# VectorE's low halves of the probabilities behind the masked scores, feed-forward preparation spread over more steps, and blocks by GpSimd

**Profiler page.** How to read it: one execution, slowest core, us unless ns; L and a number is a source line. 1 busy time by engine, 2 the same in 40 slices (tenths; PEclk the granted TensorE clock), 3 DMA queues, 4 the chain that set the end, 5 groups by cost and what they waited for, 6 DMA issues and landing times. The chain is left out here.

```text
span 2436.1 us, 46282 instructions
## 1 busy us (share of the span) xinstructions
PE 2083.8 (86%) x17280; PEld 1238.5 (51%) x17280; DVE 1784.2 (73%) x3736; ACT 1379.5 (57%) x3030; POOL 1004.2 (41%) x934
## 2 busy tenths in 40 slices
PE   7576688778673689999999999999999999878998
PEld 3254455555442355555555555555556555543444
DVE  5477878888755477777777777777777777868665
ACT  3354455554643477666666676676677766643222
POOL 1056676677762333333433333333334333312221
PEclk9788889988986899999999999999999999999999
DMA  5100100100002243344434334443344333330100
GB/s 222 37 11 29 32 30 11 49 9 32 19 20 78 70 88 73 80 82 91 83 66 89 80 65 87 83 92 70 79 88 86 61 78 77 72 97 18 35 18 35
DMA packets 394816, 153.70 MB, mean 63 GB/s; under 512 B 363152, under 2 KB 374032, under 8 KB 392544
## 3 DMA queue, kind: packets, MB, share of 16 engines
q1 hardware_dynamic: 394592, 150.73, 27.1%
HBM read 48.69 MB, written 11.53 MB: 25 GB/s over the span
## 5 line engine op out<-in xcount | busy, mean ns | idle before, releaser
L1623 POOL TENSOR_TENSOR q_in_sbuf<-q_in_sbuf,sinq 128x512 f32<-128x512 f32 x128 | 228.7, 1787 | 685.3 <-ACT q_in_sbuf L1755 571.4
L1767 ACT ACTIVATE xp<-xp,nm 128x128 f32<-128x128 f32 (+3 forms) x512 | 281.3, 550 | 373.4 <-DVE nm L1848 373.4
L789 ACT ACTIVATE weights<-bank,unit 128x512 f32<-128x512 f32 x320 | 210.5, 686 | 273.6 <-PE bank L592 272.0
L1819 DVE SCALAR_TENSOR_TENSOR probs_lo<-xp,rl,probs_hi 128x128 f16<-128x128 f32 (+3 forms) x512 | 270.5, 590 | 100.5 <-ACT probs_hi L1732 100.5
L513 POOL CAST weights_hi<-weights 128x1024 f16<-128x1024 f32 (+1 forms) x192 | 212.5, 1119 | 161.3 <-ACT weights L789 144.0
L1848 DVE CUSTOM_DVE_ANT_0 xp<-bank,mask,cs 128x128 f32<-128x128 f32 (+3 forms) x512 | 250.1, 543 | 0.0
L1732 ACT ACTIVATE probs_hi<-xp,rl 128x128 f16<-128x128 f32 (+3 forms) x512 | 244.1, 549 | 0.7 <-DVE rl L1868 0.7
L1649 PE MATMUL bank<-xT_hi,wq_hi 128*128 128x512 f16 x512 | 197.1, 385 | 50.2 <-DVE yacc L1863 44.8
L1649 PE MATMUL bank<-p1T_hi,v_hi 128*128 128x128 f16 x1280 | 222.8, 220 | 0.6 <-DMA p1T_lo<-probs_lo 0.6
L1630 POOL TENSOR_TENSOR qf<-q_in_sbuf,t 128x512 f32<-128x512 f32 x160 | 205.1, 1282 | 43.4 <-POOL q_in_sbuf L1623 17.3
L1649 PE MATMUL bank<-p1T_hi,v_lo 128*128 128x128 f16 x1280 | 222.7, 220 | 0.0
(11 more groups left out here) (315 smaller groups left out, 5717.6 us busy)
## 6 DMA issues: line engine op xcount, KB each, us to landing
raw_q<-in_wq SPq DMA_DIRECT2D x8, 1024.0 KB, 5.4
raw_o<-in_wo SPq DMA_DIRECT2D x8, 1024.0 KB, 5.4
x_front<-in_x SPq DMA_DIRECT2D x4, 1024.0 KB, 5.6
q_stack<-q_hi SPq DMA_DIRECT2D x256, 16.0 KB, 1.8
xb<-in_x SPq DMA_DIRECT2D x4, 1024.0 KB, 5.3
wup<-in_wup SPq DMA_DIRECT2D x3, 1024.0 KB, 11.2
fused_scratch<-fused SPq DMA_DIRECT2D x12, 256.0 KB, 2.9
x_scratch<-xb SPq DMA_DIRECT2D x3, 1024.0 KB, 4.3
```

Source lines behind the costliest of these rows:

```text
L789: act.activation(px[:, p % 2, i, :], bank_of(("x", p, i))[:, :], ACT.Exp, scale=unit[:, 0:1]).then_inc(s_ed, 1)
L1623: pool.tensor_tensor(qs[:, i % 2, :], qs[:, i % 2, :], rope["sink" if u[0] == "k" else "sinq"][:, :], ALU.mult).then_inc(s_rot, 1)
L1767: ins = act.activation(x, x, ACT.Exp, scale=-1.0, bias=nm[:, m % 3, t:t + 1], accum_out=ls[:, m % 3, t:t + 1])
L1819: ins = dve.scalar_tensor_tensor(pr[1][:, m % 2, c], xp[:, m % 3, c], rl[:, m % 3, t:t + 1], pr[0][:, m % 2, c], ALU.mult, ALU.subtract)
```

**Starting point.**

| | value |
|---|---|
| median of 3 runs | 2440.4 us |
| profiled execution | 2437.93 us, span 2436.1 us, mean granted clock 0.942 |
| PE / DVE / ACT / POOL busy over the span | 2083.8 / 1784.2 / 1379.5 / 1004.2 us |
| 1100 to 1200 us (attention): PE / DVE / ACT / POOL busy | 94.09 / 73.71 / 70.58 / 34.40 us |
| 2100 to 2150 us (last group): PE / DVE / ACT / POOL busy | 40.04 / 40.34 / 27.24 / 15.49 us, clock 0.90 |
| 2200 to 2250 us (feed-forward, first batch): the same | 40.91 / 41.53 / 14.75 / 16.14 us, clock 0.93 |

**Computes.**

```python
def layer2(x):                       # attention; 32 heads of 128, groups of 4 share k and v
    q = rope((x @ Wq.T))             # per head
    k = rope(x @ Wkr.T) and (x @ Wdk.T) @ Wupk.T, side by side
    v = (x @ Wdk.T) @ Wupv.T
    scores = where(causal, q @ k.T / sqrt(128), -1e9)
    return (softmax(scores) @ v) @ Wo.T

def ternary(W):                      # scale * {-1, 0, 1}
    s = mean(abs(W))
    return s * clip(round(W / s), -1, 1)

def oct_linear(xp, W):               # S_OCT: signs of octonion products
    M = einsum('jik,jod->koid', S_OCT, ternary(W))
    return einsum('...id,koid->...ko', xp, M)

def layer3(x):
    gate, up = oct_linear(x, w_gate), oct_linear(x, w_up)
    return oct_linear(silu(gate) * up, w_down)

x = x + layernorm(layer2(layernorm(x)))
x = x + layernorm(layer3(layernorm(x)))
```

**Patch.** In the second attention VectorE's `probs_lo` moves from the head of a step to between the masked scores and the reciprocal of the sums. In the last group the preparation for the feed-forward is cut into smaller pieces over more steps (with the transposes two steps later). In the feed-forward GpSimd makes the blocks of two of the eight units, each block after the one before, VectorE two in place of four, ScalarE four as before; all make the gate's blocks of a column before the up's, and TensorE waits for each apart.

```diff
@@ FeedForwardStart, loads and GpSimd @@
-        if i == 12:
+        if i == 15:
             sp.wait_ge(self.s_cp, 2)
             sp.dma_start(self.xb[:, :, :], self.x2[0].rearrange("(t p) d -> p t d", p=P)).then_inc(self.s_x, 16)
-        if i in (15, 18):
-            n = (15, 18).index(i)
+        if i in (16, 20):
+            n = (16, 20).index(i)
             pool.wait_ge(self.s_ve, n + 1)
             pool.tensor_tensor(self.rs, self.ve, self.C["mhalf"][:, 0:TT], ALU.pow).then_inc(self.s_rs, 1)
-        if i == 16:
+        if i in (17, 18):
             pool.wait_ge(self.s_x, 16)
-            for t in range(TT):
+            for t in (2 * i - 34, 2 * i - 33):
...
@@ FeedForwardStart, VectorE @@
         if i == 4:
             abs_sum(0, 2)
+        if i == 5:
             abs_sum(2, 1)
         if i == 8:
             abs_sum(1, 2)
-        if i == 9:
+        if i == 10:
             dve.wait_ge(self.s_gm, 3)
...
-        if i in (10, 11):
-            ternary(i - 10)
-        if i in (14, 17):
-            if i == 17:
-                dve.wait_ge(self.s_ad, TT)
-            statistics()
-        if i == 15:
-            dve.wait_ge(self.s_cp, 2)
-            normalise(1, self.s_nd)
-        if i == 18:
-            normalise(2, self.s_xn)
+        if i in (11, 12, 13, 14):
+            ternary((i - 11) // 2, (i - 11) % 2)
+        if i in (12, 13, 14, 15):
+            statistics(i - 12, False)
+        if i in (16, 17):
+            normalise(1, (2 * i - 32, 2 * i - 31), self.s_nd)
+        if i in (18, 19):
+            statistics(2 * i - 36, True)
+            statistics(2 * i - 35, True)
+        if i == 20:
+            normalise(2, range(TT), self.s_xn)
@@ attention1 @@
-            return {NH + 3: [("t", 0), ("t", 1)], NH + 4: [("t", 2), ("t", 3)]}.get(n, [])
+            return {NH + 5: [("t", 0), ("t", 1)], NH + 6: [("t", 2), ("t", 3)]}.get(n, [])
...
                 for n in STEPS:
-                    if 0 <= n - 3 < NH:
-                        probs_lo(n - 3)
                     for u in roped(n - 1):
                         roped_lo(u)
...
                     if 0 <= n - 2 < NH:
                         masked_scores(n - 2)
+                    if 0 <= n - 3 < NH:
+                        probs_lo(n - 3)
+                    if 0 <= n - 2 < NH:
                         sum_reciprocal(n - 2)
@@ feed_forward1 @@
-        OURS = tuple(i for i in range(8) if i not in ACT_UNITS)
+        POOL_UNITS = (2, 3)
+        DVE_UNITS = (0, 1)
         def expand(eng, c, units, done):
-            for i in units:
-                for n, whole in enumerate((tg, tu)):
+            for n, whole in enumerate((tg, tu)):
+                for i in units:
...
+                blocks = Chain(pool, s_ep)
+                def block_copy(eng, dst, src, s):
+                    blocks.settle()
+                    blocks.tick(eng.tensor_scalar(dst, src, s, None, ALU.mult))
+                for c in range(3):
+                    expand(pool, c, POOL_UNITS, block_copy)
                 pool.wait_ge(s_sg, 16)
                 for k in range(HT):
+                    if k + 3 < 8:
+                        if k:
+                            pool.wait_ge(s_td, k)
+                        expand(pool, k + 3, POOL_UNITS, block_copy)
+                        blocks.settle()
...
                 def gate_and_up(b, m):
                     i, w = b * HT + m, width(m)
-                    if b == 0:
-                        c = (m * P + w - 1) // OH
-                        pe.wait_ge(s_ev, 2 * len(OURS) * (c + 1))
-                        pe.wait_ge(s_ea, 2 * len(ACT_UNITS) * (c + 1))
-                    for bank, tern, filled in ((bank_g, tg, s_gf), (bank_u, tu, s_uf)):
+                    for j, (bank, tern, filled) in enumerate(((bank_g, tg, s_gf), (bank_u, tu, s_uf))):
+                        if b == 0:
+                            c = (m * P + w - 1) // OH
+                            pe.wait_ge(s_ev, len(DVE_UNITS) * (2 * c + j + 1))
+                            pe.wait_ge(s_ep, len(POOL_UNITS) * (2 * c + j + 1))
+                            pe.wait_ge(s_ea, len(ACT_UNITS) * (2 * c + j + 1))
...
-                            expand(dve, m + 2, OURS, block_copy)
+                            expand(dve, m + 2, DVE_UNITS, block_copy)
```

More of the change, by code:

```diff
@@ L1326, in abs_sum, with statistics @@
                               apply_absolute_value=True).then_inc(self.s_am, 1)
-        def statistics():
-            for t in range(TT):
-                ch.tick(dve.bn_stats(self.st[:, t, :], self.row(t)))
+        def statistics(t, added):
+            if added:
+                dve.wait_ge(self.s_ad, t + 1)
+            ch.tick(dve.bn_stats(self.st[:, t, :], self.row(t)))
+            if t < TT - 1:
+                return
             ch.settle()
@@ L1335, in statistics, with normalise, ternary @@
             dve.tensor_scalar(self.ve, self.mv[:, :, 1], EPS, None, ALU.add).then_inc(self.s_ve, 1)
-        def normalise(n, done):
+        def normalise(n, tiles, done):
             dve.wait_ge(self.s_rs, n)
-            for t in range(TT):
+            if n == 1:
+                dve.wait_ge(self.s_cp, 2)
+            for t in tiles:
                 dve.tensor_scalar(self.nb[:, t, :], self.row(t), self.mv[:, t, 0:1], self.rs[:, t:t + 1],
                                   ALU.subtract, ALU.mult).then_inc(done, 1)
-        def ternary(k):
+        def ternary(k, h):
             raw, above, n = self.raw[k], self.above[k], 4 * OH
             dst = self.compact[k].rearrange("p c o -> p (c o)")
[L1346 to L1355, removed]
+            c = slice(h * n, (h + 1) * n)
+            ch.settle()
+            ch.tick(dve.tensor_scalar(above, raw[:, c], self.half[:, k:k + 1], None, ALU.is_gt))
+            ch.settle()
+            ins = dve.scalar_tensor_tensor(dst[:, c], raw[:, c], self.nhalf[:, k:k + 1], above, ALU.is_lt,
+                                           ALU.subtract)
+            if h == 0:
+                ch.tick(ins)
+            else:
+                ins.then_inc(self.s_cp, 1)
         if i == 4:
             abs_sum(0, 2)
+        if i == 5:
             abs_sum(2, 1)
@@ L1977, in feed_forward1 @@
         s_ea = sc.sem("s3_blocks_by_act")
+        s_ep = sc.sem("s3_blocks_by_pool")
         s_tm = sc.sem("s3_down_thresholded")
@@ L2282, in _ @@
                 for c in range(2):
-                    expand(dve, c, OURS, block_copy)
+                    expand(dve, c, DVE_UNITS, block_copy)
                 for b in range(B):
```

**Estimate beforehand.** The prediction took TensorE as the second attention's bound, not quite alone because it waited for banks VectorE had not emptied. Gains of 47, 9 and 4 us summed to 60 us, giving 2380 us, range 2354 to 2408.

**After the run.** Change in run time: -3.1%.

The changed kernel takes 2363.99 us (median of 4 runs, 2361.95 to 2367.42) beside 2440.31 us before: a ratio of 0.9692, 95% interval 0.9675 to 0.9709. It was predicted faster, at 2380 us with a range of 2354 to 2408 us.

The account below looks back on a forecast made before the run.

Parts of the forecast that it names:

- TensorE's waits for banks in the attention would nearly vanish for 47 us: Second attention: about nine tenths of TensorE's 44.8 us yacc wait, some of 24.0 us before scores, and low clock: 47 us.
- a low granted clock after such pauses: Second attention: the low clock that follows TensorE's pauses would go too, counted within the 47 us.
- the full 3 us a head: Second attention: yacc released earlier, but by less than 3 us a head, since roped_lo still waits for ScalarE's roped high half.
- 0.4 us was estimated: Second attention: VectorE's loop 0.4 us shorter a head, with weights and maxima falling into the wait for roped high half.
- TensorE is the bound of this attention once its waits are gone: Second attention: TensorE the bound but not quite alone, busy 94% of a sampled 100 us, waiting for banks VectorE had not emptied.
- The last group's 9 us: Last group of heads: spreading ternary and layernorm work removes most of TensorE's 9.6 and 6.7 us waits: 9 us.
- The feed-forward's 4 us: Feed-forward: VectorE makes half as many blocks, gate first; TensorE's 5.6 us wait shrinks, first batch follows ScalarE: 4 us.
- The prediction's way to a slower kernel: GpSimd's chained blocks and later layernorm starve TensorE, VectorE's loop 0.2 us longer: about 2470 us; chance of slower 0.04.

**Why the prediction was right, and where its terms were off.**

**The main cause.** The change moved one operation of VectorE, the low half of the probabilities, behind the masked scores. Each head passes once through a loop of VectorE and ScalarE: reciprocal of the sums, high half of the probabilities, high and low half of the roped query, masked scores, exponentials, next reciprocal. Before the change the low half of the probabilities stood in that loop with two waits around it, 1.12 us for the high half and 1.15 us for the exponentials. A plain head took 9.72 us on VectorE, and TensorE waited for PSUM banks that VectorE had not yet emptied. Behind the masked scores the low half fills the second wait and no longer holds up the roped query: the same head takes 8.87 us, TensorE's idle time from head 16 to 112 falls from 43.4 to 3.6 us, and those 96 heads take 947.8 instead of 995.3 us. With that move alone the kernel took 0.9715 of its time before (2362.53 beside 2432.56 us), with the whole change 0.9692; the intervals overlap, so the move alone explains the measured gain, and what the other parts add is not resolved.

**That TensorE's waits for banks in the attention would nearly vanish for 47 us was right.** TensorE's wait for the accumulation before the query projection went from 44.8 to 4.1 us, its wait ahead of the scores from 24.0 only to 18.8 us, and heads 0 to 112 gained 52 us. The prediction also counted on a low granted clock after such pauses. From head 16 to 112, where most of the gain lies, the clock was 1.00 before and after and gave nothing; it rose from 0.95 to 0.97 in the first 16 heads and from 0.95 to 1.00 in the last 15. That the move would not win the full 3 us a head, since ScalarE's roped high half comes after that of the probabilities, was right too: VectorE now waits 227.8 us for it over the kernel, and in a plain head the loop got 0.85 us shorter where 0.4 us was estimated. The mean head gained only 0.50 us, since some heads, every eighth above all, got longer. How early a bank is released is not what counts by itself: with the low half behind the cosine product but ahead of the masked scores, where the accumulation starts 4.02 us after the reciprocal (5.35 us before, 3.88 us after the change), the kernel took 2685.32 us, 10% more than before. Three quarters of that loss, 1.5 of 2.0 us in a plain head, came from the low half meeting GpSimd's work there, beside which it took 3.33 instead of 1.86 us.

**That TensorE is the bound of this attention once its waits are gone was right.** With the low half one place further back, behind the reciprocal, a plain head fell from 8.87 to 8.39 us, but the mean head only from 9.89 to 9.78 us, and the kernel took 2355.59 beside 2361.44 us. TensorE was then busy for all of the 800 us looked at.

**The last group's 9 us was mis-sized, and credited to the wrong part.** In the last group of heads the preparation of the feed-forward runs beside the attention, and the prediction gave 9 us to spreading it over more steps. The last 15 heads went from 166.0 to 142.1 us. With the move alone they took 147.4 us, so 18.6 us of the 24.0 us are the move's. There was more to win there: TensorE stood idle 21.2 us in those 15 heads, 1.4 us a head, and 0.45 us a head in the 96 heads ahead of them. The whole change took 5.3 us more off them. The spreading by itself gave 5.7 us in those heads, of which the drain behind them took 3.4 us back; that kernel took 0.9987 of the time before (0.9971 to 1.0002).

**The feed-forward's 4 us did not come.** The prediction argued that VectorE has half as many blocks to make and the gate's come first. The feed-forward took 261.2 us instead of 258.9 us in the profiles. TensorE did start 0.9 us earlier, its first wait for blocks being 3.4 instead of 4.3 us. But VectorE's step in the first batch went from 4.25 to 4.67 us. Two things ate the halved work. First, VectorE's four copies took 1.40 us where eight had taken 1.39 us. With all eight on VectorE but the gate's first they took 1.85 us, so the order costs 0.46 us. In the old order the second copy of each pair stays on the same 64 partitions and starts after 0.11 to 0.13 us, in the new order each copy changes the partitions and takes 0.23 us. Beside GpSimd's blocks the copies slow down further, 0.64 to 0.69 us a pair. Second, GpSimd's product with the signs now comes behind its blocks and meets VectorE's threshold, which takes 1.31 instead of 0.48 us; before, it met the low half of the hidden values, which now takes 0.68 instead of 1.09 us. With the blocks given back to VectorE but the gate's still first, the step was 4.73 us and the kernel's ratio 0.9698, the same as with them. The 2 us of the whole feed-forward are near what that stage varies by between profiles (258.3 to 260.1 us with the old code, 260.1 to 261.2 us with the new order); the length of the step is not.

**What was feared did not come.** The prediction's way to a slower kernel was TensorE starved by GpSimd's blocks and the later layernorm. The drain between the last head and the first block took 27.4 us beside 27.0 us, and TensorE's first wait for blocks got shorter.

**The sum.** 47 us, 9 us and 4 us made 60 us; the spans differ by 75.9 us: 52.0 us in heads 0 to 112, 24.0 us in the last group, 2.7 us in work ahead of the heads that the change does not touch, less 0.4 us in the drain and 2.3 us in the feed-forward. The measured time lies in the range because the term that carries it was nearly right and the one most undersized, the last group, has the same cause. That the whole came within 16 us is in part luck: the last group gave 15 us more than forecast, the attention 5 us more, and the feed-forward 6 us less, by profiles that differ by 2.7 us in work that is the same.

**What to carry to other kernels.**

When two engines hand work to each other within every step of a pipeline, write down the ring of operations from one step's hand-over to the next's, with the waits in it, and move whatever is not in the ring into the waits that remain. Judge a place by the ring it leaves and by which other engine works at that time, not by how early some buffer becomes free: one place further up cost 10%, mostly by meeting GpSimd, and the right one won 3%. Once the matmul engine was busy all the time, a ring shorter by another 0.48 us in a plain head was worth only 5.9 us of 2361 us.

When GpSimd is given part of VectorE's small copies, look at what VectorE's other operations in the same window cost, and at what GpSimd's other work now meets. When many small copies cover half of the partitions each, try the order that keeps neighbours on the same half: here the other order made eight copies take 1.85 instead of 1.39 us.

**What the runs showed of the hardware that was not expected.**

An operation of VectorE that has two inputs in SBUF can take almost three times as long when it meets GpSimd. With the low half of the probabilities in the stretch where GpSimd makes the rotary product and sum, its four shapes (128, 256, 384 and 512 columns) between 1100 and 1900 us took on average 651, 1386, 854 and 741 ns; in the kernel before they took 380, 519, 637 and 797 ns. The two extremes in the kernel with the low half in between (busy us, mean ns):

```profile
L1819 DVE SCALAR_TENSOR_TENSOR probs_lo<-xp,rl,probs_hi 128x256 f16<-128x256 f32 x64 | 88.7, 1386 | 0.0
...
L1819 DVE SCALAR_TENSOR_TENSOR probs_lo<-xp,rl,probs_hi 128x512 f16<-128x512 f32 x65 | 48.1, 741 | 0.0
```

GpSimd's operations kept their 1.27 us in that kernel, so the one that came second did all the waiting. The Trainium skill, "SBUF — State Buffer", section "Who interferes with whom", says that a VectorE instruction with two SBUF inputs contends with a GpSimd instruction that reads SBUF, and that whoever issues first has the shared ports for its whole instruction; these durations agree.

In the kernel before it was GpSimd that lost: its product with the sines took 1812 ns on average between 1100 and 1900 us and 1271 ns after the change. ScalarE waited for GpSimd's result before the roped high half in only 9 of the 77 heads there before and 10 of the 81 after, so in most heads that gain lay off the path.

The threshold of the feed-forward, with one matrix as input, shows the same size: 0.48 us alone and 1.31 us where it starts beside GpSimd's product with the signs, which kept its 1.04 us.

That the order of small copies on one engine changes the distance between their starts was not expected either. VectorE's second copy on the same 64 partitions started 0.11 to 0.13 us after the first, a copy on the other 64 partitions 0.22 to 0.24 us after. ScalarE's four gate and four up copies for units 4 to 7 took 2.39 us from first start to what follows in the old order (starts 0.23 to 0.26 us and 0.34 to 0.36 us apart in turn) and 2.92 us with the gate's four first. Whether it is the half of the partitions or something that goes with it, no run isolates.
